# Criss-cross attention on 8 cores: halves of x load into used-up places of the mixed channels, which are laid out anew

**Profile.** The page is one execution under the profiler, slowest core; times in us unless marked ns, Lnnn a source line. Parts: engine busy times, 40 slices in busy tenths (PEclk is TensorE's granted clock), DMA queues, the critical chain, the costliest instruction groups (busy, mean ns, idle before and its releaser), DMA issues.

```text
span 481.2 us, 16597 instructions; the slowest of 8 cores (469.1 to 481.2 us)
## 1 busy us (share of the span) xinstructions
PE 449.6 (93%) x5759; PEld 411.4 (85%) x5762; DVE 387.9 (81%) x555; ACT 290.9 (60%) x764; POOL 152.8 (32%) x161
## 2 busy tenths in 40 slices
PE   8999999889999989889998999989799999799996
PEld 4799998578888877779997989989799999799985
DVE  3899998878888878599777878778668888587885
ACT  5599997689898888445435353534343435345461
POOL 6444444844444241142313132231213130313030
PEclk9999999999999999999999999999989999899999
DMA  8999994848887799598796978887887887878372
GB/s 211 324 309 329 304 301 159 204 122 200 205 198 175 197 220 221 122 281 202 220 226 190 235 209 218 236 192 223 193 262 203 212 225 210 228 206 224 106 229 100
DMA packets 40256, 103.84 MB, mean 216 GB/s; under 512 B 6384, under 2 KB 12272, under 8 KB 40176
## 3 DMA queue, kind: packets, MB, share of 16 engines
q1 hardware_dynamic: 40176, 102.79, 78.6%
HBM read 80.35 MB, written 22.41 MB: 214 GB/s over the span
## 4 chain that ended last, share of the span: by engine, by line
PE 60%; DMA 19%; DVE 9%; issue 7%; ACT 2%; POOL 2%; SPq 1%; DVEq 1%; ACTq 0%; POOLq 0%
DMA out<-xo 12%; PE banks L717 12%; PE banks L730 9%; PE banks L817 6%; DMA xo<-xt 6%; PE banks L824 6%; PE banks L818 6%; PE banks L633 4%; PE banks L626 4%; PE banks L629 3%; PE banks L644 3%; DVE xo L1201 3%; PE banks L609 3%; PE banks L614 2%; PE banks L662 2%
## 5 line engine op out<-in xcount | busy, mean ns | idle before, releaser
L817 PE MATMUL banks<-op_hi,w_hi 128*128 128x384 f32 x336 | 118.5, 353 | 12.5 <-DVE xo L1201 12.2
L818 PE MATMUL banks<-op_hi,w_lo 128*128 128x384 f32 x336 | 114.3, 340 | 0.0
L1201 DVE TENSOR_TENSOR xo<-banks,xo 128x768 f32<-128x768 f32 x83 | 78.3, 954 | 38.0 <-PE banks L824 37.5
L955 ACT CAST op_hi<-mixed 128x768 fp32r<-128x768 f32 x72 | 59.6, 831 | 55.0 <-PE banks L824 49.5
L963 ACT ACTIVATE xo<-xo,bias_out 128x384 f32<-128x384 f32 x96 | 53.9, 608 | 49.2 <-DMA xo<-xt 48.7
L717 PE MATMUL banks<-pt_cols,xc 128*64 128x96 f32 x1536 | 74.9, 251 | 5.2 <-issue 2.9
L585 POOL TENSOR_TENSOR e_in<-e_in,factor_t 96x384 f32<-96x384 f32 x24 | 23.6, 985 | 174.6 <-DMA e_in<-row_exps 161.4
L817 PEld LDWEIGHTS banks<-op_hi,w_hi 128*128 128x128 f32 x336 | 63.3, 188 | 16.7 <-issue 14.6
L717 PEld LDWEIGHTS banks<-pt_cols,xc 128*64 128x64 f32 x1536 | 67.0, 138 | 11.5 <-issue 7.6
L730 PEld LDWEIGHTS banks<-pt_rows,xr 32*128 32x128 f32 x2304 | 67.8, 189 | 8.0 <-issue 7.9
L730 PE MATMUL banks<-pt_rows,xr 32*128 32x96 f32 x2304 | 71.8, 275 | 1.4 <-DMA xr<-x 0.8
(11 more groups left out here) (86 smaller groups left out, 746.1 us busy)
## 6 DMA issues: line engine op xcount, KB each, us to landing
xc<-x SPq DMA_DIRECT2D x96, 192.0 KB, 4.3
xr<-x SPq DMA_DIRECT2D x96, 192.0 KB, 5.6
xo<-xt SPq DMA_DIRECT2D x48, 384.0 KB, 4.5
out<-xo SPq DMA_DIRECT2D x47, 384.0 KB, 4.7
xa<-xt SPq DMA_DIRECT2D x22, 768.0 KB, 10.4
row_exps<-e_rows SPq DMA_DIRECT2D x24, 144.0 KB, 4.0
e_in<-row_exps SPq DMA_DIRECT2D x24, 144.0 KB, 5.8
xa<-xt SPq DMA_DIRECT2D x8, 192.0 KB, 5.2
```

Of the source, the lines that this page charges most:

```text
L817: nc.tensor.matmul(y, w_hi[weight][:, k, cols], hi[:, k, :], start=first and k == 0, stop=False, skip_group_check=True)
L818: nc.tensor.matmul(y, w_lo[weight][:, k, cols], hi[:, k, :], start=False, stop=False, skip_group_check=True)
L955: nc.scalar.copy(whole(op_hi[n % HI]), operand(p, q)).then_inc(op_hi_made, 1)
L1201: nc.vector.tensor_tensor(xo[b][:, :, :], banks[chain][:, :, 0:TOK], xo[b][:, :, :], ALU.add).then_inc(beta_read if chain == BETA else alp ...
```

**Starting point.**

| what | value |
|---|---|
| time, median of 3 runs | 485.57 us |
| profiled execution: its own time, and the span of its slowest core (core 2) | 482.92 us, 481.2 us |
| spans of cores 0 to 7 | 471.8, 478.4, 481.2, 475.6, 473.8, 471.0, 469.1, 478.5 us |
| their granted clocks | 1.000, 0.992, 0.989, 1.000, 0.996, 1.000, 0.996, 0.986 |
| core 2, busy over the span: TensorE, VectorE, ScalarE, GpSimd | 449.6, 387.9, 290.9, 152.8 us |
| core 2, 90 to 218 us (columns): TensorE, VectorE, ScalarE busy of 128 us | 116.77, 104.78, 101.08 us |
| 202 to 482 us: TensorE busy of 280 us, least and most of the 8 cores | 256.46, 262.20 us |
| core 2, DMA busy share in 270 to 310 us and in 350 to 390 us | 0.83, 0.85 |
| one load of a half of x into `xo`, one store from it (384 KB each), median | 4.5 us, 4.7 us |

**Task.**

```
# x: (8, 96, 96, 512) f32; Wq, Wk: (512, 64); Wv: (512, 512); all in f32
q = x @ Wq + bq;  k = x @ Wk + bk;  v = x @ Wv + bv
sv = einsum('bhwc,bgwc->bhwg', q, k)        # along the column
sv = where(eye(H)[:, None, :], -1e30, sv)   # its own place is masked
sh = einsum('bhwc,bhuc->bhwu', q, k)        # along the row
a = softmax(concatenate([sv, sh], -1), -1)
y = einsum('bhwg,bgwc->bhwc', a[..., :H], v) + einsum('bhwu,bhuc->bhwc', a[..., H:], v)
out = y * gamma + x
```

**Change tried.**

- `mixed` is laid out as channels, rows, columns (`[P, KC, H, W]`) instead of group by group.
- From the second pair on, three of the four halves of x (RIGHT_2, RIGHT_1, LEFT_2) load into the places of `mixed` that belonged to the pair before, once that pair's fifth or seventh product is through. LEFT_1 keeps its tile and waits for its store. SyncE's order of loads and stores changes with it.
- The turned row maxima and row sums are no longer copied out of PSUM: they and two small tiles (`row_part`, `inv`) live in PSUM bank 5. The column scores have three banks instead of four, and the transpose of the row sums waits until the first gap is made.
- In the last pair, product S4 comes ahead of S3.

```diff
...
     kq_at = SBUF_BASE + 4 * KC * H * W
     free_at = kq_at + 4 * H * W
-    mixed = Place(nc, SBUF_BASE, kq_at).tensor("mixed", [P, GR, KC, R, W])
+    mixed = Place(nc, SBUF_BASE, kq_at).tensor("mixed", [P, KC, H, W])
     kq = Place(nc, kq_at, free_at).tensor("kq", [P, H * W])
...
-    per_query = b.tensor("per_query", [H, 8, 2, SC])
-    nmax_col, nmax, gap, sum_col, shrink, row_part, total, inv = (
-        [per_query[:, i, j, :] for j in range(2)] for i in range(8))
+    per_query = b.tensor("per_query", [H, 6, 2, SC])
+    nmax_col, nmax, gap, sum_col, shrink, total = ([per_query[:, i, j, :] for j in range(2)] for i in range(6))
...
-    nmax_row_t = b.tensor("nmax_row_t", [H, W])
-    sum_row_t = b.tensor("sum_row_t", [H, W])
...
-    xo = [d.tensor(f"xo{i}", [P, KH, TOK]) for i in range(4)]
+    xo_first = [d.tensor(f"xo{i}", [P, KH, TOK]) for i in range(4)]
...
-    mixed_lo = [nc.alloc_sbuf_tensor_at(f"mixed_lo{g}", [P, KC, R, W], FP32R, offset=SBUF_BASE + g * 4 * KC * TOK) for g in range(GR)]
+    mixed_lo = [nc.alloc_sbuf_tensor_at(f"mixed_lo{half}", [P, KH, H, W], FP32R, offset=SBUF_BASE + half * 4 * KH * H * W) for half in range(2)]
...
-    B_Z, B_PT, B_S, B_NMAX, B_SUM, B_F = (0, 1, 2), 3, (4, 5, 6, 7), 1, 2, 4
+    B_Z, B_PT, B_S, B_STATS, B_F = (0, 1, 2), 3, (4, 6, 7), 5, 4
     C_Z, ALPHA, BETA = (4, 5, 6, 7), 0, 1
...
+    nmax_row_t = bank[B_STATS][0:H, 0:W]
+    sum_row_t = bank[B_STATS][0:H, W:2 * W]
+    row_part, inv = ([bank[B_STATS][0:H, 2 * W + (2 * i + j) * SC:2 * W + (2 * i + j + 1) * SC] for j in range(2)] for i in range(2))
...
     def mixed_col(i, s):
-        return mixed[:, :, :, :, i * S + s].rearrange("c g k r -> c k g r")
+        return mixed[:, :, :, i * S + s]
     def mixed_bank(s):
-        return bank[B_Z[s]][:, 0:KC * H].rearrange("c (k g r) -> c k g r", k=KC, r=R)
+        return bank[B_Z[s]][:, 0:KC * H].rearrange("c (k h) -> c k h", k=KC)
...
     N = len(PRODUCTS)
-    def rows_flat(t):
-        return t.rearrange("c k r w -> c (k r w)")
     def part(p, half, side):
-        return rows_flat(mixed[:, 2 * p + side, half * KH:(half + 1) * KH, :, :])
+        rows = slice((2 * p + side) * R, (2 * p + side + 1) * R)
+        return mixed[:, half * KH:(half + 1) * KH, rows, :].rearrange("c k r w -> c k (r w)")
...
         half, side = (None, None, None, (0, 0), (0, 1), (1, 1), (1, 0))[q]
         return part_lo(p, half, side)
+    def order(p):
+        return (0, 1, 2, 3, 5, 4, 6) if p == PAIRS - 1 else range(N)
+    XO_AFTER = {RIGHT_2: 4, RIGHT_1: 6, LEFT_2: 6}
+    def xo(p, b):
+        if p == 0 or b == LEFT_1:
+            return xo_first[b][:, :, :]
+        return mixed[:, b, 2 * (p - 1) * R:2 * p * R, :].rearrange("c (g r) w -> c g (r w)", g=2)
     def x_half(t, p, b):
         group, half = ((0, 0), (1, 1), (1, 0), (0, 1))[b]
...
                 sp.wait_ge(col_mixed[S - 1], GC)
                 sp.wait_ge(factor_made, CH)
+            elif b == LEFT_1:
+                sp.wait_ge(stored[b], p * 16)
             else:
-                sp.wait_ge(stored[b], p * 16)
-            sp.dma_start(xo[b][:, :, :], x_half(xt, p, b)).then_inc(xo_loaded[b], 16)
+                sp.wait_ge(product_made, 2 * (N * (p - 1) + XO_AFTER[b] + 1))
+            sp.dma_start(xo(p, b), x_half(xt, p, b)).then_inc(xo_loaded[b], 16)
...
-            wait_out(b, p)
-            sp.dma_start(x_half(out, p, b), xo[b][:, :, :]).then_inc(stored[b], 16)
+            sp.dma_start(x_half(out, p, b), xo(p, b)).then_inc(stored[b], 16)
         def load_xr(g):
             for r in range(R):
                 load_row(g, r)
         load_xr(1)
-        load_xo(LEFT_1, 0)
         load_exps(2)
         load_xr(2)
         load_exps(3)
-        for b in (RIGHT_2, RIGHT_1, LEFT_2):
+        for b in (LEFT_1, RIGHT_2, RIGHT_1, LEFT_2):
             load_xo(b, 0)
         load_xr(3)
-        for p in range(PAIRS):
-            more = p < PAIRS - 1
+        for p in range(PAIRS - 1):
             store_out(LEFT_1, p)
             if p < PAIRS - 2:
                 load_exps(2 * p + 4)
                 load_xr(2 * p + 4)
-            if more:
-                load_xo(LEFT_1, p + 1)
-            if p < PAIRS - 2:
                 load_exps(2 * p + 5)
                 load_xr(2 * p + 5)
+            load_xo(LEFT_1, p + 1)
+            load_xo(RIGHT_2, p + 1)
             store_out(RIGHT_2, p)
             store_out(RIGHT_1, p)
-            if more:
-                load_xo(RIGHT_2, p + 1)
-                store_out(LEFT_2, p)
-                load_xo(RIGHT_1, p + 1)
-                load_xo(LEFT_2, p + 1)
+            load_xo(RIGHT_1, p + 1)
+            load_xo(LEFT_2, p + 1)
+            store_out(LEFT_2, p)
+        for b in (LEFT_1, RIGHT_1, RIGHT_2):
+            store_out(b, PAIRS - 1)
         for m in range(KH):
             sp.wait_ge(alpha_read, 4 * PAIRS + m)
-            sp.dma_start(x_half(out, PAIRS - 1, LEFT_2)[:, m, :], xo[LEFT_2][:, m, :]).then_inc(stored[LEFT_2], 16)
+            sp.dma_start(x_half(out, PAIRS - 1, LEFT_2)[:, m, :], xo(PAIRS - 1, LEFT_2)[:, m, :]).then_inc(stored[LEFT_2], 16)
         for b in range(4):
             sp.wait_ge(stored[b], (PAIRS + (b == LEFT_2)) * 16)
...
             pe.wait_ge(q_cols_made, i + 1)
             pe.wait_ge(k_cols_made, i + 1)
+            if i == 1:
+                pe.wait_ge(row_exps_made, GR - 2)
             for s in range(S):
                 score_col(i, s)
...
-            if i >= 4:
-                pe.wait_ge(col_scores_masked, i - 2)
+            pe.wait_ge(col_scores_masked, i - 1)
...
             if i == 0:
                 pe.wait_ge(consts_made, 1)
                 pe.wait_ge(row_max_made, GR)
-                turn(bank[B_NMAX][0:H, 0:W], nmax_row[:, :], W).then_inc(nmax_turned, 1)
+                turn(nmax_row_t, nmax_row[:, :], W).then_inc(nmax_turned, 1)
             if i == 2:
                 pe.wait_ge(row_exps_made, GR)
-                turn(bank[B_SUM][0:H, 0:W], sum_row[:, :], W).then_inc(sum_turned, 1)
+                pe.wait_ge(gap_made, 1)
+                turn(sum_row_t, sum_row[:, :], W).then_inc(sum_turned, 1)
...
                       (3, within(turn_p_cols, 0, 1))])
-        def product(p, q):
+        def product(p, i):
+            q = order(p)[i]
             weight, chain, first = PRODUCTS[q]
-            n = p * N + q
+            n = p * N + i
             pe.wait_ge(op_hi_made, n + 1)
             if n == 0:
                 pe.wait_ge(wv_lo_made, W_COUNT)
...
             nc.vector.tensor_reduce(nmax_col[j % 2][:, 0:n], p_cols[j % PC][:, 0:n, :], axis=AX.X, op=ALU.max,
                                     negate=True).then_inc(col_max_made, 1)
-        def turn_sums_back():
-            dve.wait_ge(sum_turned, 1)
-            nc.vector.tensor_copy(sum_row_t[:, :], bank[B_SUM][0:H, 0:W]).then_inc(sum_t_made, 1)
         def join_max(j):
             n = chunk_size(j)
             if j == 0:
                 dve.wait_ge(nmax_turned, 1)
-                nc.vector.tensor_copy(nmax_row_t[:, :], bank[B_NMAX][0:H, 0:W]).then_inc(nmax_t_made, 1)
-                dve.wait_ge(nmax_t_made, 1)
             dve.wait_ge(col_max_made, j + 1)
             nc.vector.tensor_tensor(nmax[j % 2][:, 0:n], nmax_col[j % 2][:, 0:n], nmax_row_t[:, chunk_cols(j)],
                                     ALU.min).then_inc(joint_max_made, 1)
...
```

More of the change, by code:

```diff
@@ L210, in criss_cross_attention @@
     nmax_turned = sem("nmax_turned")
-    nmax_t_made = sem("nmax_t_made")
     sum_turned = sem("sum_turned")
-    sum_t_made = sem("sum_t_made")
     xc_loaded = sems("xc_loaded", XC)
@@ L316, in criss_cross_attention @@
     N = len(PRODUCTS)
-    def rows_flat(t):
-        return t.rearrange("c k r w -> c (k r w)")
     def part(p, half, side):
-        return rows_flat(mixed[:, 2 * p + side, half * KH:(half + 1) * KH, :, :])
+        rows = slice((2 * p + side) * R, (2 * p + side + 1) * R)
+        return mixed[:, half * KH:(half + 1) * KH, rows, :].rearrange("c k r w -> c k (r w)")
     def part_lo(p, half, side):
-        return rows_flat(mixed_lo[2 * p + side][:, half * KH:(half + 1) * KH, :, :])
-    def whole(t):
-        return t[:, :, :].rearrange("c k t -> c (k t)")
+        rows = slice((2 * p + side) * R, (2 * p + side + 1) * R)
+        return mixed_lo[half][:, :, rows, :].rearrange("c k r w -> c k (r w)")
     def operand(p, q):
         if q == 2:
-            return whole(t1)
+            return t1[:, :, :]
         half, side = ((1, 0), (0, 0), None, (0, 0), (0, 1), (1, 1), (1, 0))[q]
@@ L344, in operand_lo @@
         if q < 2:
-            return whole(op_lo[q])
+            return op_lo[q][:, :, :]
         if q == 2:
-            return whole(t1_lo)
+            return t1_lo[:, :, :]
         half, side = (None, None, None, (0, 0), (0, 1), (1, 1), (1, 0))[q]
         return part_lo(p, half, side)
+    def order(p):
[5 more added lines that the diff above has]
```

(56 more changed lines are left out.)

**Estimate beforehand.** The prediction took TensorE to bound the last stage, idling mostly for an earlier sum's read-out. It summed 485.6 - 8 - 2 + 1 = 476.6 and predicted 476.5 us, range 469 to 484.

**After the run.** Run time went up by 9.1%.

The changed kernel takes 527.84 us, the median of four runs (526.23 to 531.43), against 485.31 us of the kernel before (four runs, 481.23 to 486.06). The ratio is 1.0905 with a 95% interval of 1.0822 to 1.0988: slower by 9%.

What follows compares the result with a forecast made beforehand.

Steps and rivals of the forecast that it cites:

- That TensorE bounds the last stage and idles for the read-out of an earlier sum, 12.2 us on the slowest core: Last stage, from about 205 us: TensorE busy 256 to 262 of 280 us, waiting 12.2 us in nine for that read-out.
- That most of the chain store, load, bias goes because three of four halves no longer wait for a store: Last stage: store (5.39 us), load (9.37 us), bias, then queued cast and read-out; most goes as three halves load into `mixed`.
- 8 us gained on the slowest core, 4 us of the wait left: Last stage, slowest core: of TensorE's 12.2 us read-out wait, 8 us goes and 4 us stays; next cores gain 3 to 4.
- 2 us from a cheaper eviction into `mixed`: Column stage: simpler pattern may save 0.1 us per eviction (840 ns on ScalarE, 848 on VectorE); counted as 2 us gained.
- The net of the column stage, 1 us forecast: Column stage: 2 us gained by the eviction into `mixed` against 1 us lost by three score banks and later turned sums.
- 1 us lost by three score banks and the later transpose: Column stage: three score banks instead of four, and turned sums waiting for the first gap, cost 1 us.
- The last pair's reordering at 0: Last pair of the last stage: the reordering trades one wait for another, 0 us.
- The strongest way to no gain: Core 7, clock 0.986, keeps most of its 6.4 us wait through busy DMA; third score bank starves TensorE: 486 us; within 1%: 0.22.

**Why the prediction was wrong.**

The main cause is one line of SyncE's program. The change moved the load of LEFT_1 for the next pair behind the exponentials and the row loads of group 2p+5, and these row loads wait for a row mix in the middle of the pair. In the pair read, it goes out at 275.95 us, ScalarE waits 5.01 us for its landing, and TensorE stands 4.32 us and starts again at a lower granted clock; over the stage such waits are 45.2 us on the slowest core, where it waited 12.2 us before. The kernel before with this move alone took 520.8 us against 480.2 us (ratio 1.085; the whole change had 1.0905). The changed kernel with the load put back took 475.5 us, ratio 0.986, and with the load as late as ever, but ScalarE's cast ahead of its bias, 470.2 us, ratio 0.977.

- **That TensorE bounds the last stage and idles for the read-out of an earlier sum, 12.2 us on the slowest core: right.** That wait ended on the read-out of a sum of the ALPHA chain, and it does so in the changed kernel too, now with 45.2 us that the view puts under the name of ScalarE's cast.
- **That most of the chain store, load, bias goes because three of four halves no longer wait for a store: wrong, and this is the step that failed.** The chain on the slowest core of the kernel before had a store of 5.39 us and then a load of 9.37 us, issued at 240.76 us. In SyncE's order of the kernel before, the `xo` load between the row loads of 2p+4 and the exponentials of 2p+5 is LEFT_1, the one half that keeps its tile and its wait. The prediction took the chain's buffer name for all four halves, and didn't price the new place of the LEFT_1 load at all. SyncE's rows of the kernel before show it:

```profile
237.95 2.08 SPq L435 DMA_DIRECT2D xr<-x  x4
240.76 0.35 SPq L465 DMA_DIRECT2D xo<-xt  x1
241.20 0.38 SPq L443 DMA_DIRECT2D e_in<-row_exps  x1
```

- **8 us gained on the slowest core, 4 us of the wait left: the late load turned the sign; with that load put back the gain is of the forecast's size.** With LEFT_1's load in its old place this wait is 1.5 to 1.9 us on every core, where the kernel before had 4.9 to 12.2, and the time is 475.45 us against 480.19, ratio 0.986 (0.979 to 0.994); the forecast of 476.5 from 485.6 us is a ratio of 0.981. That the sizes agree so well is in part luck, for the sum counted 2 us from an eviction that gave nothing. (With the load late and the cast ahead of the bias the wait is 1.5 or 1.6 us on every core, for another reason: the read-out no longer stands behind that bias.) The way to the gain is another than was said: LEFT_1 still waits for its store, but the store leaves earlier. In the kernel before, SyncE stood in the issue of LEFT_2's load until LEFT_2's store had landed, and issued LEFT_1's store at 283.13 us although its sum was read out at 280.94, 2.19 us late. So freeing three halves helped the fourth through the queue. That this lag alone is the gain was not isolated. The read-out and SyncE's rows in the kernel before:

```profile
279.98 0.96 DVE L1201 TENSOR_TENSOR xo<-banks,xo 128x768 f32<-128x768 f32 x1 [1.74 <-PE banks L824]
...
277.55 0.38 SPq L474 DMA_DIRECT2D out<-xo  x1
278.02 4.96 SPq L465 DMA_DIRECT2D xo<-xt  x2
283.13 0.96 SPq L474 DMA_DIRECT2D out<-xo  x1
```

With the halves in `mixed` and LEFT_1's load put back, the store follows the end of the read-out by 0.13 us, and from 205 us on ScalarE waits 3.2 us for loads into `xo` and 0.8 us for loads into `mixed`, where the loads of x kept it waiting 48.7 us before:

```profile
276.24 0.96 DVE L1201 TENSOR_TENSOR xo<-banks,xo 128x768 f32<-128x768 f32 x1 [1.80 <-PE banks L831]
...
277.33 0.34 SPq L480 DMA_DIRECT2D out<-xo  x1
...
ACT xo L970 <- DMA xo<-xt: 3.2, 1, 3.2
...
ACT mixed L970 <- DMA mixed<-xt: 0.8, 3, 0.4
```

- **2 us from a cheaper eviction into `mixed`: wrong in the term.** The eviction takes 849 ns on ScalarE and 866 ns on VectorE in the new layout, where it was 840 and 848. The simpler pattern is worth nothing here. The net of the column stage, 1 us forecast, was 1.2 us measured at the first product's start, but not by this term, and the cores of one run lie up to 6 us apart there. VectorE is busy 84.3 us of 90 to 205 us where it was 92.2; two small operations whose operand now lies in PSUM take 10.0 us less (below). That this moved the start is not shown.
- **1 us lost by three score banks and the later transpose: not seen.** The start of the last stage came no later. Neither part was run by itself.
- **The last pair's reordering at 0: open.** Its effect was not isolated; nothing that remained of TensorE's waits points to it.
- **The strongest way to no gain** was put into busy DMA and the third score bank, at 486 us. Neither was what cost the time. The loads did take 6.5 us in the median into `mixed`, where loads into `xo` took 4.5 before, yet without the late LEFT_1 they cost TensorE nothing that its waits show.
- **The clock** was in no term. It follows the stall: 1.00 in 270 to 282 us, then the wait, then 0.60 in the 3.7 us after it, where matmuls stand 0.32 us apart and not 0.18, so part of that stretch ran at 1.2 GHz and not at 2.4. After the waits that end at 259.9, 315.5 and 455.0 us it is 0.58, 0.50 and 0.50 over a stretch as long. The windows view of core 0 (us; busy of TensorE, its weight loads, VectorE, ScalarE, GpSimd; clock, DMA share, GB/s):

```profile
282.40:287.30 4.90, 0.60 (x6) 0.39 (x5) 2.90 (x4) 3.66 (x7) 0.78 (x1) 0.96 0.80 292
287.30:291.00 3.70, 3.67 (x16) 3.46 (x16) 0.74 (x1) 1.01 (x2) 2.83 (x2) 0.60 0.28 109
270.00:282.00 12.00, 12.00 (x149) 11.66 (x148) 8.91 (x10) 3.07 (x5) 0.83 (x1) 1.00 0.70 181
```

So waits of 33 us more, and matmuls 13.2 us longer after them, became 42.5 us. What would have caught it: for every DMA whose place in the queue changes, name the last wait ahead of it and the time at which that wait ends, add the landing (4.5 us at the median, 9.6 at most in the kernel before), and ask what stands behind its consumer on an engine that works in order. The row mix of 2p+3 ends three products before the pair's end, at 2.1 us each, and ScalarE comes to the bias after the first of those; the page before already had 48.7 us of ScalarE waiting for `xo`, so there was no slack to give away.

The Trainium skill says of ScalarE and VectorE that their queues are strictly first in, first out (TensorE: Matmul & The Clock Gate, section on the array's architectural detail). The trace agrees: with the cast ahead of the bias it starts 2.11 us after the cast before it (267.90 and 270.01 us), so its input and its place are ready by then in that kernel; behind the bias, which waited 5.01 us for its load, it starts 6.87 us after (276.50 and 283.37). Moving it ahead took TensorE's stall away.

**What to carry to other kernels.**

A queue that issues all transfers in program order has a price for each place in it: a load moved behind another inherits that one's wait, even when both are free of each other in data. Read a diff of such a queue line by line, and ask of each moved transfer when it can go out now and who stands behind its consumer. On a compute engine, put work that feeds the bottleneck ahead of work that waits for a DMA; here the swap of two lines on ScalarE did about as much (ratio 0.977, interval 0.971 to 0.984) as restoring the load's place (0.986, interval 0.979 to 0.994).

**What was unexpected of the hardware.**

VectorE's tiny statistics operations (96x6) were not cheap in the kernel before. Over 90 to 205 us, by form, first the kernel before, then the changed one (busy us, mean ns):

```profile
L1072 DVE TENSOR_TENSOR per_query<-per_query,nmax_row_t 96x6 f32<-96x6 f32 x15 | 9.3, 619 | 1.7 <-DVE per_query L1066 0.3
L1066 DVE TENSOR_TENSOR per_query<-per_query,nmax_row_t 96x6 f32<-96x6 f32 x15 | 5.5, 364 | 1.5
```

```profile
L1065 DVE TENSOR_TENSOR per_query<-per_query,banks 96x6 f32<-96x6 f32 x15 | 2.4, 157 | 1.5
L1071 DVE TENSOR_TENSOR per_query<-per_query,banks 96x6 f32<-96x6 f32 x15 | 2.4, 157 | 1.5
```

With one operand in PSUM the same arithmetic takes 157 ns, where with both in SBUF it took 619 and 364. The timeline of the kernel before shows with whom they collided: each ends when a copy of GpSimd that gathers columns of queries or keys ends (123.14 and 123.12 us, 123.93 and 123.90).

```profile
122.67 0.47 DVE L1066 TENSOR_TENSOR per_query<-per_query,nmax_row_t 96x6 f32<-96x6 f32 x1
123.25 0.68 DVE L1072 TENSOR_TENSOR per_query<-per_query,nmax_row_t 96x6 f32<-96x6 f32 x1
```

```profile
122.38 0.74 POOL L560 COPY q_cols<-kq 64x288 f32<-64x288 f32 x1
123.18 0.72 POOL L561 COPY k_cols<-kq 64x288 f32<-64x288 f32 x1
```

In the changed kernel such an operation runs in 0.16 us in the midst of a gather copy (121.52 us, within the copy from 121.40 to 122.14). The Trainium skill has a VectorE operation with two SBUF inputs and a GpSimd operation that reads SBUF block each other for a whole instruction (SBUF — State Buffer, section on the two separate sides); the trace agrees, and shows an operand in PSUM as a way round it. It is a side gain, (619 - 157 + 364 - 157) ns x 15 = 10.0 us of VectorE's busy time, in a stage where VectorE isn't the limit (busy 92.2 of the 115 us before, TensorE 105.7).
